# Edges of a graph network laid out over 128 partitions of 392 in place of 125 of 400

**Profile.** How to read it: one execution, slowest core, us unless ns; L and a number is a source line. 1 busy time by engine, 2 the same in 40 slices (tenths; PEclk the granted TensorE clock), 3 DMA queues, 4 the chain that set the end, 5 groups by cost and what they waited for, 6 DMA issues and landing times. The chain is left out here.

```text
span 6977.0 us, 123957 instructions
## 1 busy us (share of the span) xinstructions
PE 5563.5 (80%) x24517; PEld 3746.3 (54%) x24517; DVE 5673.7 (81%) x22654; ACT 3510.2 (50%) x8785; POOL 3961.2 (57%) x3226
## 2 busy tenths in 40 slices
PE   5999788888886998999657777878699999999700
PEld 3555456565554777777546666666444444444300
DVE  6999577777776877877688888888799999999777
ACT  3666555555552222222178777778455454454300
POOL 1222588888875888888667666666444444444300
PEclk8999898999997777777667776667899999999855
DMA  6999666666653444443322222222222222222399
GB/s 232 371 371 371 230 176 176 182 186 181 185 175 100 119 117 118 119 116 116 93 67 73 68 68 67 68 67 63 81 95 96 96 97 95 96 98 95 139 406 399
DMA packets 891250, 1057.91 MB, mean 152 GB/s; under 512 B 332103, under 2 KB 511529, under 8 KB 890878
## 3 DMA queue, kind: packets, MB, share of 16 engines
q1 hardware_dynamic: 650094, 835.88, 35.6%
q0 software_dynamic: 212560, 167.19, 10.0%
q10 hardware_dynamic: 28224, 51.39, 1.9%
HBM read 493.64 MB, written 573.75 MB: 153 GB/s over the span
## 5 line engine op out<-in xcount | busy, mean ns | idle before, releaser
L1530 PE MATMUL f_pH<-f_hT,F1T 128*128 128x512 f32 x1568 | 707.5, 594 | 0.0
L1536 PE MATMUL f_pF<-f_GT,F2T 128*128 128x512 f32 x1568 | 705.3, 592 | 0.0
L1149 POOL DMA_INDIRECT tab_z<-e_O,e_OB x400 | 481.7, 1204 | 320.8 <-DVE e_O L1082 169.8
L1451 POOL TENSOR_TENSOR f_r<-f_vu,half 128x4 f32<-128x4 f32 x196 | 199.6, 1018 | 793.4 <-DVE f_vu L95 793.4
L233 POOL DMA_INDIRECT g_XS<-tab_h,g_IB x400 | 539.1, 1348 | 124.1 <-issue 102.8
L514 ACT ACTIVATE g_signs<-g_pF,g_FB 125x400 f32<-125x400 f32 x800 | 468.9, 594 | 261.8 <-PE g_pF L476 258.6
L233 POOL DMA_INDIRECT g_XS<-tab_xx,g_IB x400 | 524.1, 1310 | 124.3 <-issue 118.8
L233 POOL DMA_INDIRECT e_XX<-tab_x,e_IB x400 | 513.6, 1284 | 141.7 <-issue 141.7
L233 POOL DMA_INDIRECT g_XD<-tab_xx,g_IB x400 | 524.4, 1311 | 121.9 <-issue 117.3
L1563 ACT ACTIVATE f_GT<-f_pH,fb 128x512 f32<-128x512 f32 x784 | 539.0, 687 | 101.6 <-PE f_pH L1530 99.5
L793 POOL DMA_INDIRECT tab_x<-g_O,g_OB x400 | 493.5, 1234 | 130.1 <-issue 128.9
(11 more groups left out here) (473 smaller groups left out, 16949.8 us busy)
## 6 DMA issues: line engine op xcount, KB each, us to landing
tab_xx<-X SPq DMA_DIRECT2D x196, 512.0 KB, 4.8
tab_st<-g_ST SPq DMA_DIRECT2D x200, 265.6 KB
tab_z<-g_zero SPq DMA_DIRECT2D x100, 512.0 KB
X<-in_x SPq DMA_DIRECT2D x196, 256.0 KB, 4.7
tab_h<-H1N SPq DMA_DIRECT2D x196, 256.0 KB, 4.7
tab_x<-X SPq DMA_DIRECT2D x196, 256.0 KB, 4.9
f_X<-tab_x SPq DMA_DIRECT2D x196, 256.0 KB, 2.7
f_Z<-tab_z SPq DMA_DIRECT2D x196, 256.0 KB, 2.9
```

Of the source, the lines that this page charges most:

```text
L1149: pool.indirect_dma_start(k.z_t[0:N, :], bass.IndirectOffsetOnAxis(OB[:, st.slot, t:t + 1], 0), O[:, st.slot, t], None, bounds_check=last_ ...
L1530: nc.tensor.matmul(pH[c][:, :], k.F1T[:, c], hT[:, st.slot % 2], start=True, stop=True).then_inc(up_done, 1)
L1536: last = nc.tensor.matmul(pF[:, :], k.F2T[:, c], GT[:, st.slot % 2, c], start=c == 0, stop=c == 3)
```

**Timings so far.**

- median time: 6979.13 us
- profiled execution, its own time: 6978.86 us
- span of its profile: 6977.0 us
- PE busy: 5563.5 us, 80%
- VectorE (DVE) busy: 5673.7 us, 81%
- ScalarE (ACT) busy: 3510.2 us, 50%
- GpSimd (POOL) busy: 3961.2 us, 57%
- data moved by DMA: 1057.91 MB

**Task.**

```python
# two GATv2 layers (edges and self loops), then the edge attention of a pre-norm block
h = maximum(layernorm(x), 0)
for W_l, W_r, att, bias in two_layers:               # N x 128, 4 heads of 32
    xl, xr = h @ W_l, h @ W_r
    e = einsum('ehc,hc->eh', leaky_relu(xl[src] + xr[dst]), att)
    ex = exp(e - segment_max(e, dst)[dst])
    alpha = ex / (segment_sum(ex, dst)[dst] + 1e-16)
    h = relu(segment_sum(alpha * xl[src], dst) + bias)
x = x + h
h = maximum(layernorm(x), 0)
ln = layernorm(h, g, b); Q, K, V = ln @ WQ.T, ln @ WK.T, ln @ WV.T
xi = relu(Q[dst] + K[src] + s_concat @ WS.T)         # per edge
alpha = segment_softmax(xi @ w_a, dst)
z = segment_sum(alpha * (V[src] + xi @ WE.T), dst)
y = h + z * (1 + sigmoid(deg * w_g + b_g))
y2 = y + ffn(layernorm(y)); return x + y2 * squeeze_gate(mean(y2))
```

**Change tried.** E is rounded up from 50,000 edges to 128 x 392 = 50,176. The first 127 partitions hold 392 edges each, the last one 216 and 176 padding edges with source and destination N, which is beyond the last row of the tables, so that the bounds check of the indirect DMAs drops them. There are 98 batches of 4 x 128 in place of 100 of 4 x 125. The setup loads the edges in two parts (127 rows of 392, and the rest) and writes the padding first; two or three small tiles are cleared at the start of the GAT passes, and the second pass waits for that before its last gathers.

```diff
-EP = 125
+EP = 128
 def build(nc, N, E, a):
-    T = E // EP
-    assert T * EP == E and T % B == 0
+    real = E
+    T = -(-E // (EP * B)) * B
+    E = T * EP
+    full, rest = real // T, real % T
 ...
@@ setup, sync
-                dst2 = a["dst"].rearrange("(p t) -> p t", t=T)
-                sp.wait_ge(pads, 3)
-                sp.dma_start(dint[:, 1:T + 1], dst2).then_inc(edges_in, 16)
-                sp.dma_start(dint[1:EP, 0:1], dst2[0:EP - 1, T - 1:T], allow_slow_non_contiguous=True).then_inc(edges_in, 16)
-                sp.dma_start(dint[0:EP - 1, T + 1:T + 2], dst2[1:EP, 0:1], allow_slow_non_contiguous=True).then_inc(edges_in, 16)
-                sp.dma_start(sint[:, :], a["src"].rearrange("(p t) -> p t", t=T)).then_inc(edges_in, 16)
+                dst2, src2 = (a[n][0:full * T].rearrange("(p t) -> p t", t=T) for n in ("dst", "src"))
+                dst3, src3 = (a[n][full * T:real].rearrange("(p t) -> p t", p=1) for n in ("dst", "src"))
+                sp.wait_ge(pads, 5)
+                sp.dma_start(dint[0:full, 1:T + 1], dst2).then_inc(edges_in, 16)
+                sp.dma_start(dint[full:EP, 1:rest + 1], dst3).then_inc(edges_in, 16)
+                sp.dma_start(dint[1:EP, 0:1], dst2[:, T - 1:T], allow_slow_non_contiguous=True).then_inc(edges_in, 16)
+                sp.dma_start(dint[0:full - 1, T + 1:T + 2], dst2[1:full, 0:1], allow_slow_non_contiguous=True).then_inc(edges_in, 16)
+                sp.dma_start(dint[full - 1:full, T + 1:T + 2], dst3[:, 0:1], allow_slow_non_contiguous=True).then_inc(edges_in, 16)
+                sp.dma_start(sint[0:full, :], src2).then_inc(edges_in, 16)
+                sp.dma_start(sint[full:EP, 0:rest], src3).then_inc(edges_in, 16)
                 sp.wait_ge(above_clear, 1)
-                sp.dma_start(above_i[1:EP, :], dst2[0:EP - 1, :]).then_inc(edges_in, 16)
+                sp.dma_start(above_i[1:EP, :], dst2).then_inc(edges_in, 16)
@@ setup, gpsimd
                 pool.memset(dint[:, :], -1).then_inc(pads, 1)
+                pool.wait_ge(pads, 1)
+                pool.memset(dint[EP - 32:EP, rest + 1:T + 1], N).then_inc(pads, 1)
+                pool.memset(sint[EP - 32:EP, rest:T], N).then_inc(pads, 1)
+                pool.wait_ge(pads, 3)
@@ gat_second, gpsimd
             pool.memset(F[:, :, :], 0.0).then_inc(head_clear, 1)
+            pool.memset(ends[:, :, :], 0.0).then_inc(head_clear, 1)
+            pool.memset(XJ[:, :, :], 0.0).then_inc(head_clear, 1)
 ...
             run_steps(pool, NB, [(0, fetch), (7, write_rows)])
+            pool.wait_ge(head_clear, 3)
```

More of the change, by code:

```diff
@@ L416, in _ @@
                 pool.wait_ge(st_out[s], 16 * ((NB - 1 - s) // DEEP + 1))
-            pool.wait_ge(head_clear, 1)
+            pool.wait_ge(head_clear, 2)
             gather(pool, F[:, :, :].rearrange("p h c -> p (h c)"), k.st_t, k.idxE[:, 0:1], pool.to_reg(E - 1)).then_inc(head_in, 16)
@@ L1666, in build @@
 def build(nc, N, E, a):
-    T = E // EP
-    assert T * EP == E and T % B == 0
+    real = E
+    T = -(-E // (EP * B)) * B
+    E = T * EP
+    full, rest = real // T, real % T
+    assert full == EP - 1 and rest > 0
     NG = -(-N // GROUP)
@@ L1899, in _ @@
                     c.put(v.tensor_scalar(att[i][:, :], headmask[:, :], col[n][:, :], None, ALU.mult))
-                v.wait_ge(edges_in, 80)
+                v.wait_ge(edges_in, 128)
                 c.put(v.tensor_copy(d[:, :], dint[:, :]))
```

**Effect.** The kernel now needs 5.7% less time.

The changed kernel takes 6591.82 us (median of 4 runs, 6586.55 to 6597.34), against 6989.65 us for the kernel before over the 4 runs that it is compared with: ratio 0.943, 95% interval 0.939 to 0.947.

A forecast was written before the change was run, and what follows sets the result against it. The prediction took GpSimd to bound the first two edge passes, with VectorE holding up GpSimd in the third. It summed -80 + 15 + 10 - 18 + 13 = -60 us, and -10 at the joins, to 6910 us, range 6800 to 6985.

The forecast's parts named there:

- What bounded the first two passes before: First two edge passes: GpSimd issuing indirect DMAs with fixed gaps is the bound, 12.9 and about 12.8 us a batch.
- the sizing of one indirect DMA: First two edge passes: 128 rows last as long as 125, or 1.34 us for 1.31 by the row; +15 us entered.
- the way in which the kernel could end slower: GpSimd's descriptor writing over more DMA engines lengthens each indirect DMA by 0.1 us, +157 us, 7070 us; slower given 0.09.
- Two batches less in each pass: Three edge passes: two batches fewer in each, at 12.9, 12.8 and 14.4 us a batch, save 80 us.
- easier latency at the joins: At the joins: easier DMA latency may add -10 us to the sum.
- 512 columns in place of 500 in the third pass: Third edge pass: TensorE and ScalarE work on 512 columns for 500, costing 10 us.
- The head: Start of the kernel: -18 us for stores of the edge tables spreading, +13 us for the setup's loads of 127 rows.
- the loads of 127 rows: Setup: loads of 127 rows may spread badly over the DMA engines and cost 10 to 15 us.
- The wait behind the edge tables: Node pass's first load waits 29 us behind the edge-table stores; with 128 partitions these spread, 15 to 20 us less.

**Why the prediction was wrong.**

Main cause: each indirect DMA of GpSimd became 0.19 to 0.28 us shorter, because 128 rows divide evenly over 16 shares where 125 divide over five at most, and in the first two edge passes of the kernel before GpSimd issued these DMAs back to back and was the bound. With the kernel before changed in this alone (three padding rows added to every gather and scatter) 242 of its 6999 us went; with the changed kernel back on 125 rows in this alone, 283 us came back (6592 to 6875). The changed kernel is 398 us faster by the timings of the result and 407 by the timing of the kernel before that was taken beside these two runs (6999 us). Of the 407 us, the shorter indirect DMAs are therefore 242 to 283, depending on what else is in place, and the rest of the layout (98 batches, plain transfers over 128 partitions) 124 to 164.

- What bounded the first two passes before was read rightly: eight gathers and their gaps of 0.30 us filled the first (12.9 us a batch). That this bound would stay was not. GpSimd now takes 10.98 us a batch (last gather less first, 1074 us, over 97.75 batches), but PE's transposes of what it gathers come every 11.27 us once the pass is under way, and PE waits for a gather 2 times in the pass where it waited 62 times. With 128 rows in place of 125 in the new layout, the gathers of the first pass end 187 us sooner, and 28 of these are lost behind the last gather, where the other engines catch up.
- The step that failed is the sizing of one indirect DMA. The prediction took it to be 1.31 us or, by the row, 1.34, and entered +15 us. It measured 1.03 to 1.06 us in that pass, and the term is -242 to -283 us. The prediction itself drew on the division for the plain stores at the head (0.34 of the DMA engines busy is close to five of 16, 0.31) and did not carry it over to the indirect DMAs, which have the same 125 rows. It named a change of this term by 0.1 us as the way in which the kernel could end slower, added that it could as well be shorter, and gave that side of it no room: 0.1 us off each would already have been 6910 - 157 = 6753 us, and the range ended at 6800.
- A kernel of gathers alone shows the cause by itself: 998 ns for 128 rows, 991 for 112, 1074 to 1082 for 126, 120 and 100, 1277 for 125, 1381 for 124 and 2608 for 127. The largest divisor up to 16 of these is 16, 16, 14, 15 and 10, 5, 4 and 1, and the packets of the trace fall into exactly so many shares (16 of 8 rows for 128, 5 of 25 rows for 125, one of 127 rows for 127). Neither the count of rows nor whether it is a multiple of 16 gives this order.
- The Trainium skill (DMA: Bandwidth & Descriptors, "Why a DMA increments its semaphore by 16 and not by 1") states the rule for the number of DMA engines of a transfer, issued by GpSimd or not: the largest number up to 16 that divides the slowest dimension of both sides, with an exception for some direct copies of GpSimd. The shares above agree with it. The section gives no length of the issuing instruction by it; that came from the run.
- Two batches less in each pass were put at 80 us, and 10 more for easier latency at the joins. With the gathers at 125 rows in the new layout the three passes are 42, 41 and 44 us shorter, of which 26, 26 and 29 are the batches by their length before. Of the rest, 14 us of the first pass lie behind its last gather (98 us to the next pass before, 84 then); in the second and the third about 15 us lie inside the batches and stay unexplained. The 10 us put for 512 columns in place of 500 in the third pass do not show.
- The second pass gave less than the first (143 us against 202). Its scatters shortened by 0.21 us where gathers shortened by 0.27, and GpSimd now waits there for VectorE's output (11.8 us in 300; before, its scatters waited for nothing). In the third, where GpSimd waited for VectorE already, shorter gathers and scatters gave next to nothing: 1487 us with them in the old layout and 1477 without, 1424 with them in the new layout and 1433 without.
- The short indirect DMAs are worth less in the old layout: they shorten the first pass by 120 us there and by 160 in the new one, which makes up most of the difference between 283 and 242. In the old layout with short gathers the first pass took 1267 us; gathers wait for the store that frees their buffer (8.4 us in 300) and VectorE for its own (24.7 us in 300), neither of which the changed kernel does. That the plain transfers of 125 partitions hold it back is argued from these waits; no run changed them alone.
- The head was sized rightly in sum (-5 us put, +3.6 measured up to the node pass). The setup's last load comes 19.7 us later (23.2 to 42.9 us), 17.0 of them by the loads of 127 rows (10 to 15 had been put), since with these cut into 112 and 15 rows the first instruction starts at 25.9 us. The wait behind the edge tables falls from 29.1 to 13.1 us (15 to 20 had been put).
- The node pass became 13 us longer, which the sum had no term for: the DMA engines moved 362 GB/s for 371 before (350 to 700 us), busy throughout in both (1.00 and 1.02). Every kernel with the new layout has it (363 GB/s with gathers of 125 rows, 362 with the setup's loads cut), the old layout with gathers of 128 rows does not (371). The nodes' own transfers are the same; what makes them slower stays open.

**What to carry to other kernels.**

Look at the partition count of every transfer, and above all at that of indirect DMAs: it should have 16 as a divisor, and a few padding rows that the bounds check drops are cheaper than a count that divides badly (128 rows 1.00 us, 125 rows 1.28, 127 rows 2.61). Where an engine issues such DMAs back to back and is the bound, the length of one is the first thing to measure in a change of layout. When an engine gets faster, ask which engine is next: here the gathers alone would have given 187 us in the first pass, and 160 remained. A range must have room on both sides for a term of some 1,600 repeats when nothing in the trace fixes it.

**What the runs showed of the hardware.**

- In all ten counts tried, an indirect DMA of n rows went in as many equal shares as the largest divisor of n up to 16, and no packet held more than eight rows of 512 bytes: one gather is 32 packets for 128 rows, 80 for 125, 272 for 127.
- One gather of 512-byte rows takes GpSimd, by the rows of a share: 0.95 us (64 rows, 4 a share), 0.99 (112, 7), 1.00 (128, 8), 1.07 (126, 9), 1.28 (125, 25), 1.38 (124, 31), 2.61 (127, 127), about 13 ns a row of the share from 9 rows on. Fewer than 16 shares cost something of their own: 1.08 us for 120 rows, 15 shares of 8. From issue to landing it is 2.5 us for 128 rows, 3.4 for 125, 7.8 for 127.
- Dropped rows cost nothing that shows: with three of 128 rows beyond the table the gathers last 1.05 to 1.06 us in the first pass, as in the changed kernel.
- Plain transfers of 127 rows hold the queue that issues them: the issues that followed them lasted up to 7.0 us in place of 0.4, and none over 1 us with the transfers cut into 112 and 15 rows.
